# The fp16 high half of the softmax probabilities: cast by GpSimd from the fp32 exponential, or a second exponential of ScalarE

### Which function is being tuned?

```python
x = x + _L0_attn_ref(_layernorm(x, axis=-1), ...)       # x: 8 x 512 x 512
x = x + _L0_xattn_ref(_layernorm(x, axis=-1), ctx_1024, ctx_1024, ...)   # ctx: 8 x 77 x 512
x = x + _L0_ffn_ref(_layernorm(x, axis=-1), ...)        # shared FFN + 8 routed experts, top 2

# inside _L0_attn_ref, 16 heads of width 32, latent rank 64:
    latent = jnp.einsum('btc,rc->btr', hidden_states, basis_w)
    lt = jnp.einsum('btr,hrs->bhts', latent, head_mats)
    att = jnp.einsum('bhts,bus->bhtu', lt, latent) * (1.0 / math.sqrt(R))
    att = jnp.where(causal[None, None], att, jnp.float32(-jnp.inf))
    att = jax.nn.softmax(att, axis=-1)
    v = (hidden_states @ v_w.T + v_b).reshape(B, T, H, head_dim).transpose(0, 2, 1, 3)
    y = att @ v
```

### What was edited?

ScalarE takes the fp32 exponential only. GpSimd waits for it and for the transpose that last read the buffer, copies the fp32 tile to fp16, waits for that copy, and subtracts. The semaphore of the exponentials counts one a tile in place of two.

```diff
--- before.py
+++ after.py
@@ -320,7 +320,7 @@
         dve_waits, pool_waits = sem("dve_waits"), sem("pool_waits")
 
         scores_ready, max_done, exp_done = sem("scores_ready"), sem("max_done"), sem("exp_done")
-        probs_low = sem("probs_low")
+        probs_high, probs_low = sem("probs_high"), sem("probs_low")
         pT_loaded = [sem(f"pT_loaded{n}") for n in range(STEPS)]
         sp_waits = sem("sp_waits")
         y_ready, sums_done, y_normed = ffn.y_ready, sem("sums_done"), sem("y_normed")
@@ -554,7 +554,10 @@
                 nc.gpsimd.memset(k_diag[:], 0.0).then_inc(ones_set, 1)
 
                 def split_probs(t, j):
-                    pool.wait_ge(exp_done, (t.g + j + 1) * 2)
+                    wait(pool, pT_loaded[j % STEPS], loads_before(t.b, j))
+                    wait_apart(pool, exp_done, t.g + j + 1, pool_waits)
+                    nc.gpsimd.tensor_copy(high_of(probs16, j), probs_of(j)).then_inc(probs_high, 1)
+                    wait_apart(pool, probs_high, t.g + j + 1, pool_waits)
                     nc.gpsimd.tensor_tensor(low_of(probs16, j), probs_of(j), high_of(probs16, j), ALU.subtract).then_inc(probs_low, 1)
 
                 def split_later(name):
@@ -662,8 +665,6 @@
                     act.wait_ge(max_done, t.g + k + 1)
                     wait(act, probs_low, t.g + k - 3)
                     nc.scalar.activation(probs_of(k).rearrange("p n t -> p (n t)"), src, ACT.Exp, bias=bias, scale=1.0).then_inc(exp_done, 1)
-                    wait(act, pT_loaded[k % STEPS], loads_before(t.b, k))
-                    nc.scalar.activation(high_of(probs16, k).rearrange("p n t -> p (n t)"), src, ACT.Exp, bias=bias, scale=1.0).then_inc(exp_done, 1)
 
                 def loads(t):
                     b = t.b
@@ -1034,7 +1035,7 @@
                     n = (tile + 1) * P
                     if tile == 0 and h > 0:
                         pe.wait_ge(job_done, t.done(("left", h)))
-                    wait(pe, exp_done, (t.g + (k - (BANKS - 1) if k >= BANKS else 0)) * 2)
+                    wait(pe, exp_done, t.g + (k - (BANKS - 1) if k >= BANKS else 0))
                     lhs = left[:, h % 2, tile * P:tile * P + P]
                     out = score_bank[k % BANKS]
                     nc.tensor.matmul(out[:, 0:n], lhs, t.latent[:, 0, 0:n], start=True, stop=False)
@@ -1071,7 +1072,7 @@
                             values_tile(t, k - LAG)
                         if not t.heads:
                             if k == 0:
-                                pe.wait_ge(exp_done, B * H * TT * 2)
+                                pe.wait_ge(exp_done, B * H * TT)
                             if k == 2 * FT:
                                 pe.wait_ge(y_normed, B * H)
                             ffn.pe_unit(pe, k)
```

### Where does the old version spend its time?

One profiled execution on the slowest core, in us unless ns is written; L12 is line 12 of the kernel. 1 busy time (PEld: TensorE's weight loads), 2 busy tenths in 40 slices (PEclk: granted clock), 3 DMA queues, 4 the chain that ended last, 5 costly groups with the idle time before them and its releaser, 6 DMA issues. The chain is left out here.

```text
span 2313.3 us, 47788 instructions
## 1 busy us (share of the span) xinstructions
PE 2005.7 (87%) x15882; PEld 1148.0 (50%) x15883; DVE 1211.5 (52%) x2526; ACT 1083.1 (47%) x2094; POOL 836.5 (36%) x906
## 2 busy tenths in 40 slices
PE   4668878868878878878788999999999989999997
PEld 2335555545545545545555545544444445555553
DVE  3546866756757757667668335355432223333332
ACT  2765765756657656657667324223321122222221
POOL 3865334334354344353443110006400034444442
PEclk9789989979989989989899999999999999999999
DMA  6563583564564654644756410195731135454543
GB/s 186 87 121 67 95 178 82 96 145 85 95 150 91 123 112 91 139 100 91 161 141 116 135 55 19 69 156 129 219 132 43 72 87 88 85 90 83 90 84 58
DMA packets 431292, 245.58 MB, mean 106 GB/s; under 512 B 374008, under 2 KB 374008, under 8 KB 426464
## 3 DMA queue, kind: packets, MB, share of 16 engines
q1 hardware_dynamic: 393440, 157.53, 33.8%
q0 software_dynamic: 18176, 37.83, 9.2%
q10 hardware_dynamic: 19456, 47.40, 6.7%
HBM read 95.46 MB, written 63.32 MB: 69 GB/s over the span
## 5 line engine op out<-in xcount | busy, mean ns | idle before, releaser
L558 POOL TENSOR_TENSOR dead<-dead 128x128 f16<-128x128 f32 (+3 forms) x512 | 412.2, 812 | 603.6 <-ACT dead L666 603.6
L664 ACT ACTIVATE dead<-bank,field 128x128 f32<-128x128 f32 (+3 forms) x512 | 270.2, 528 | 174.5 <-DVE field L864 159.3
L666 ACT ACTIVATE dead<-bank,field 128x128 f16<-128x128 f32 (+3 forms) x512 | 271.3, 530 | 0.0
L864 DVE TENSOR_REDUCE field<-bank 128x1 f32<-128x128 f32 (+3 forms) x512 | 241.3, 475 | 44.5 <-PE bank L1042 42.2
L356 DVE SCALAR_TENSOR_TENSOR field<-bank,field 77x512 f16<-77x512 f32 (+2 forms) x272 | 178.8, 679 | 154.4 <-ACT field L600 152.9
L928 PE MATMUL bank<-field 128*128 128x512 f16 (+4 forms) x800 | 224.9, 307 | 31.4 <-DVE field L818 24.5
L929 PE MATMUL bank<-field 128*128 128x512 f16 (+4 forms) x800 | 224.2, 306 | 0.0
L930 PE MATMUL bank<-field 128*128 128x512 f16 (+4 forms) x800 | 224.2, 306 | 0.0
L1690 PE MATMUL bank<-field,dead 128*128 x576 | 219.1, 380 | 2.3 <-DVE dead L1636 1.6
L1691 PE MATMUL bank<-field,dead 128*128 x576 | 219.0, 380 | 0.0
L1692 PE MATMUL bank<-field,dead 128*128 x576 | 218.8, 380 | 0.0
(11 more groups left out here) (195 smaller groups left out, 4489.8 us busy)
## 6 DMA issues: line engine op xcount, KB each, us to landing
field<-in_ew SPq DMA_DIRECT2D x16, 1024.0 KB, 7.5
dead<-dead SPq DMA_TRANSPOSE x512, 3.0
field<-in_x ACTq DMA_DIRECT2D x8, 1024.0 KB, 10.9
x<-field ACTq DMA_DIRECT2D x8, 1024.0 KB, 4.8
xn<-field ACTq DMA_DIRECT2D x8, 1024.0 KB, 6.3
xn_transposed<-field ACTq DMA_DIRECT2D x8, 1024.0 KB, 6.5
dead<-in_x ACTq DMA_DIRECT2D x7, 1024.0 KB, 8.0
field<-x SPq DMA_DIRECT2D x7, 1024.0 KB, 5.6
```

Source lines behind the costliest of these rows:

```text
L558: nc.gpsimd.tensor_tensor(low_of(probs16, j), probs_of(j), high_of(probs16, j), ALU.subtract).then_inc(probs_low, 1)
L664: nc.scalar.activation(probs_of(k).rearrange("p n t -> p (n t)"), src, ACT.Exp, bias=bias, scale=1.0).then_inc(exp_done, 1)
L666: nc.scalar.activation(high_of(probs16, k).rearrange("p n t -> p (n t)"), src, ACT.Exp, bias=bias, scale=1.0).then_inc(exp_done, 1)
L864: nc.vector.tensor_reduce(neg_max[:, k % STEPS:k % STEPS + 1], score_bank[k % BANKS][:, 0:n], AX_X, ALU.max, negate=True).then_inc(max_don ...
```

### How long did it take before?

| | us |
|---|---|
| median of 3 runs (lowest, highest) | 2312.51 (2308.92, 2314.02) |
| the profiled execution | 2315.07 |
| its span | 2313.3 |
| TensorE busy in the span | 2005.7 (87%) |
| VectorE busy | 1211.5 (52%) |
| ScalarE busy | 1083.1 (47%) |
| of it both exponentials of a tile, 512 of each | 270.2 + 271.3 |
| GpSimd busy | 836.5 (36%) |
| of it the low halves of the probabilities, 512 | 412.2 |

### What was expected?

TensorE and its short waits were taken to bound the middle turns, GpSimd and the DMA behind it the first. 2312.5 + 15 (first turn) - 3 (seven others) = about 2324 us, with 2305 to 2342 holding it 8 times in 10.

### What happened to the run time?

About level: a run takes 0.49% more time than it did.

The changed kernel takes 2323.47 us (median of 8 runs, 2318.56 to 2330.05) against 2311.92 us before (8 runs, 2308.92 to 2318.09): ratio 1.0049, 95% interval 1.0035 to 1.0063, slower by some 11 us.

A forecast was written before the change was run, and what follows sets the result against it.

The forecast's parts named there:

- the mechanism of the first turn: First turn: GpSimd, also splitting five weight matrices, and the DMA behind it set the pace; casts lengthen each eight-tile period.
- the loss of the first turn: First turn: 5.8 us of casts and waits per eight tiles against 2.90 us idle; about 3 us each, 15 us over five splits.
- the gain of the others: Seven other turns: freed ScalarE and slower backlogs nearly cancel, leaving 3 us of gain.
- score banks freed one exponential sooner: Seven other turns: score banks come free sooner; with other ScalarE work moved up, credited 2 us a turn.
- backlogs: Seven other turns: GpSimd backlogs behind the layernorm's scale drain more slowly, charged 1 to 2 us a turn.
- The latency step: Middle turns: a tile's latency barely moves, since the cast replaces an exponential that also stood before the subtraction.

### Why was the prediction right, and where its terms were off?

The prediction was 2324 us, between 2305 and 2342, and slower with chance 0.66; the kernel took 2323.47 us, 11.5 us over before. The range, the direction and the mechanism of the first turn held. That the sum came within 1 us is in part luck: the loss of the first turn and the gain of the others were both put too high, and the two errors have opposite signs.

**The main cause** is that GpSimd has no room for the casts in the first of the eight attention turns. There it also splits five 512 x 512 weight matrices, one every eight score tiles, and a split takes 6 us. In the profile the first turn grew from 125.8 to 136.5 us, 10.7 us. With the casts taken out of the first turn alone the kernel was level with before (ratio 1.0008, 0.9996 to 1.002). With casts in the first turn alone, and both exponentials left to ScalarE in the others, it had the whole loss: 2323.14 us against 2309.25 us, ratio 1.0055, on a chip where the full change took 2319.26 us. And with the casts kept in all turns but the weights' low halves moved to VectorE it took 2304.71 us where the kernel before took 2316.0 us (and 2302.15 us with the same move and no casts, so the casts then cost 2.6 us, with overlapping intervals). The four periods between two splits show the mechanism. Casts and their waits put about 5.1 us into each; GpSimd had stood idle for 0.79, 4.28, 2.90 and 2.30 us of them, and they grew by 4.1, 0.5, 2.0 and 2.6 us, with no idle time left but the 0.18 us that each subtraction waits for its cast. TensorE gets the transposed probabilities later: it waited 49.0 us for them in the first turn, against 34.7 us before.

**The size of the first turn's term was too large.** The prediction put 5.8 us of new work into eight score tiles (0.63 us a cast, 0.1 us for its wait), took off 2.90 us of idle time, and had 3 us for each of five splits, 15 us in all; the turn grew by 10.7 us. Cast and wait measured 0.457 + 0.18 us, 5.1 us in eight tiles. The 2.90 us were read from one period; the mean of the four is 2.57 us. And five splits bound only four periods: between the first and the last split the time went from 127.75 - 67.59 = 60.2 us to 136.79 - 67.50 = 69.3 us, by 9.1 us, 2.3 us a period, ahead of the first split it grew by 1.8 us, and from the last split to the end of the turn it did not grow (46.4 and 46.2 us). The cast was priced from another GpSimd operation of one tensor input, 772 to 775 ns for 512 columns; the cast of 512 columns took 0.61 us. The Trainium skill (GPSIMD Engine Reference, 3.1) gives an operation of GpSimd with two inputs about 2.6 cycles an element; at the 1.2 GHz of that section this is, as an estimate, 2.2 ns a column. In the trace the subtraction goes from 0.43 to 1.15 us between 128 and 512 columns, 1.9 ns a column, somewhat less than the page has, and the cast, with one input, from 0.29 to 0.61 us, 0.8 ns a column.

**The gain that was credited to the seven other turns is not shown.** The prediction took 2 us a turn for score banks freed one exponential sooner, and 1 to 2 us a turn against it for backlogs, 3 us of gain in all. The seven turns took 1106.5 us before and 1105.8 and 1106.0 us in two profiles of the change. By the medians, casts in these turns took 3.9 us off a kernel that had them in the first turn (2323.14 to 2319.26 us, intervals overlapping) and added 1.6 us to one that had none (2316.0 to 2317.59 us, ratio 0.9996 to 1.002), so neither a gain of 3 us nor none at all is established. Both parts are seen, only small: TensorE's waits for the exponentials fell from 10.8 to 5.9 us and its waits for transposes rose from 25.0 to 28.5 us, over all seven turns. That is a rise of 3.5 us where 7 to 14 us were charged, and a fall of 4.9 us where 14 us were credited. That ScalarE had 169 us less work there took nothing off TensorE's other large waits (for a normalised tile 56.2 us before and 56.7 us after, for VectorE's subtraction of a maximum 26.2 and 26.2 us). Those are the rows to read before any gain is credited to a freed engine.

**The latency step held in part.** The prediction said of the seven other turns that a tile's way to its transpose barely grows, since the cast replaces an exponential that stood there too: 0.457 + 0.18 us stand in place of 0.53 us, and the waits for transposes rose by only the 3.5 us above. In the first turn the latency has a price, which bounds what the queue did not cause: with the weights' low halves made by VectorE, adding the casts lengthened that turn from 113.1 to 117.0 us. That is 3.9 us of latency and of queue together; the rest of the 10.7 us goes with the splits in the queue.

**What stays open.** A kernel with casts in the first turn alone and one more wait of TensorE ahead of each score tile had a ratio of 1.0084 (1.0065 to 1.0102); without that wait it was 1.0055 (1.0041 to 1.0068) on another chip. The intervals overlap at their ends, and the added wait is not shown to be the cause of the difference: TensorE's wait for the exponentials was only 2.6 us longer with it, while the stage was 13.2 us longer (1116.1 against 1102.9 us). The seven turns took 1105.8, 1106.0, 1115.9 and 1101.0 us in four profiles with casts in them, and 1106.5, 1116.1, 1110.4 and 1102.9 us in four without. So profiles of that stage scatter by some 15 us, more than either term that was priced there, and no run here says why. The first turn, by contrast, repeated within 1 us in four profiles with casts in it (136.1 to 137.1 us), and took 125.8 and 123.2 us in two without them.

### What carries over to other kernels?

Price work that moves to an idle-looking engine in the stretch where its queue is fullest, not by its share of the span: GpSimd was busy 36% of the span and 86 of 126 us in the one turn that lost. Look there for the recurring period of its largest instruction and the idle time inside it; in the four periods here new work was free up to that idle time and cost about one to one beyond it. Read every period and not one: the idle time was between 0.79 and 4.28 us. And give a freed engine credit only for waits that end on it: 169 us less work of ScalarE in the seven other turns (714.0 to 544.9 us) removed 5 us of TensorE's waits there.

### What did the runs show of the hardware that was not expected?

GpSimd's subtraction of two SBUF tiles was held up while VectorE ran an instruction that reads two SBUF tiles and had begun earlier. Timeline of the kernel with casts and the weights' low halves on VectorE, first turn:

```profile
106.06 2.28 DVE L356 SCALAR_TENSOR_TENSOR field<-field 128x2048 f16<-128x2048 f32 x1
106.10 2.77 POOL L561 TENSOR_TENSOR dead<-dead 128x256 f16<-128x256 f32 x1 [0.18 <-POOL dead L559]
...
113.66 0.67 POOL L561 TENSOR_TENSOR dead<-dead 128x256 f16<-128x256 f32 x1 [0.18 <-ACT dead L665]
```

The same subtraction of 256 columns takes 0.67 us when it is alone and took 2.77 us when it began 0.04 us after VectorE's, which ended at 108.34 us: about what is left of VectorE's instruction (2.24 us) and then its own work. The Trainium skill (SBUF — State Buffer, Who interferes with whom) has this: a VectorE instruction with two SBUF inputs contends with a GpSimd instruction that reads SBUF, the contention is an exclusive lock, and the order of issue decides who is blocked. The trace agrees. Four of the five VectorE instructions of this kind met a subtraction, which then took 2.49 to 2.77 us in place of 0.43 or 0.67 us. The 68 subtractions of that turn took 61.8 us, against 53.8 us for as many in the change, 8 us for the whole move; the five splits in GpSimd's own queue had taken 30 us.

A wait of GpSimd for its own instruction before cost 0.18 us in nearly every row of the changed kernel (92.3 us in 494 waits), where the prediction had assumed 0.1 us.
